# Epsilon as a third statistics triple, interleaved aggregates, and a gated product split into high and low part

## What was changed

Each tile's statistics get nine columns in place of six. GpSimd writes the last three once, at the start: zeros in columns 6 and 7, 128 times epsilon in column 8. `bn_aggr` then reads all nine, and the instruction that added epsilon to the variance is gone; the power reads the variance from `mv`. For the attention output, the product of epsilon and the squared sum is written into column 8 ahead of the statistics. The aggregate of tile t-2 is issued behind the statistics of tile t. In the gated layer the first two matmuls wait for `x2T_hi`, and only the ones behind them for `x2T_lo`.

```diff
-        stats = sb("stats", [P, 4, TILES, 6])
+        stats = sb("stats", [P, 4, TILES, 9])
...
+            nc.gpsimd.memset(stats[:, :, :, 6:8], 0.0).then_inc(eps_ready, 1)
+            nc.gpsimd.memset(stats[:, :, :, 8:9], D * EPS).then_inc(eps_ready, 1)
             pool.wait_ge(zeroed, 4)
...
             def rsqrt(ln, b):
                 pool.wait_ge(var_ready[ln], b + 1)
-                nc.gpsimd.tensor_tensor(rstd[:, ln, tiles(b)], ve[:, ln, tiles(b)], minus_half[:, 0:SIZES[b]],
+                nc.gpsimd.tensor_tensor(rstd[:, ln, tiles(b)], mv[:, ln, tiles(b), 1], minus_half[:, 0:SIZES[b]],
                                         ALU.pow).then_inc(rstd_ready[ln], 1)
...
             def statistics(b, ln, tile):
+                written = []
+
+                def aggregate(t):
+                    dve.wait_ge(chain, written[t])
+                    return nc.vector.bn_aggr(mv[:, ln, T0[b] + t, :], stats[:, ln, T0[b] + t, :])
+
                 for t in range(SIZES[b]):
-                    last = nc.vector.bn_stats(stats[:, ln, T0[b] + t, :], tile(t))
-                link(last)
-                for t in range(SIZES[b]):
-                    last = nc.vector.bn_aggr(mv[:, ln, T0[b] + t, :], stats[:, ln, T0[b] + t, :])
-                link(last)
-
-            def variance(b, ln):
-                nc.vector.tensor_scalar(ve[:, ln, tiles(b)], mv[:, ln, tiles(b), 1], EPS, None, ALU.add).then_inc(var_ready[ln], 1)
+                    nc.vector.bn_stats(stats[:, ln, T0[b] + t, 0:6], tile(t)).then_inc(chain, 1)
+                    links[0] += 1
+                    written.append(links[0])
+                    if t >= 2:
+                        aggregate(t - 2)
+                for t in range(SIZES[b] - 2, SIZES[b]):
+                    last = aggregate(t)
+                last.then_inc(var_ready[ln], 1)
...
             def x_statistics(b):
                 dve.wait_ge(x_loaded[b], 16)
+                if b == 0:
+                    dve.wait_ge(eps_ready, 2)
                 statistics(b, LN_X, lambda t: xs[:, T0[b] + t, :])
-                variance(b, LN_X)
...
             def squared_sums(b):
                 dve.wait_ge(probs_ready, T0[b + 1])
                 s = sums[:, tiles(b)]
-                nc.vector.scalar_tensor_tensor(eps_s2[:, tiles(b)], s, EPS, s, ALU.mult, ALU.mult).then_inc(sums_ready, 1)
+                nc.vector.scalar_tensor_tensor(stats[:, LN_O, tiles(b), 8], s, D * EPS, s, ALU.mult, ALU.mult).then_inc(sums_ready, 1)
 
             def attention_out(b):
                 dve.wait_ge(o_in_psum, G0[b + 1])
+                dve.wait_ge(sums_ready, b + 1)
                 statistics(b, LN_O, lambda t: banks(b).o[:, t * D:(t + 1) * D])
-                dve.wait_ge(sums_ready, b + 1)
-                nc.vector.tensor_tensor(ve[:, LN_O, tiles(b)], mv[:, LN_O, tiles(b), 1], eps_s2[:, tiles(b)], ALU.add).then_inc(var_ready[LN_O], 1)
...
             def last_statistics(t):
                 n = T0[LAST] + t
                 dve.wait_ge(y_in_psum, LAST + t + 1)
-                link(nc.vector.bn_stats(stats[:, LN_Y, n, :], last_bank(t)[:, 0:D]))
-                link(nc.vector.bn_aggr(mv[:, LN_Y, n, :], stats[:, LN_Y, n, :]))
-                nc.vector.tensor_scalar(ve[:, LN_Y, n:n + 1], mv[:, LN_Y, n, 1:2], EPS, None, ALU.add).then_inc(var_ready[LN_Y], 1)
+                link(nc.vector.bn_stats(stats[:, LN_Y, n, 0:6], last_bank(t)[:, 0:D]))
+                nc.vector.bn_aggr(mv[:, LN_Y, n, :], stats[:, LN_Y, n, :]).then_inc(var_ready[LN_Y], 1)
...
-            def up(b, o):
+            def up_high(b, o):
-                pe.wait_ge(x2T_ready, b + 1)
+                pe.wait_ge(x2T_hi_ready, b + 1)
                 if b == 0:
                     pe.wait_ge(w12_rounded, 16)
                     if o == 1:
+                        pe.wait_ge(x2T_ready, 1)
                         wait_copied(pe, GT, 2)
...
-                for bank, ((w_hi, _, x_hi, _),) in groups:
+                for bank, ((w_hi, _, x_hi, _),) in up_groups(b, o):
                     nc.tensor.matmul(bank, w_hi, x_hi, start=True, stop=False)
+
+            def up_low(b, o):
+                groups = up_groups(b, o)
                 slow_branch(0, groups, 0)
+                pe.wait_ge(x2T_ready, b + 1)
                 for bank, ((w_hi, _, _, x_lo),) in groups:
                     last = nc.tensor.matmul(bank, w_hi, x_lo, start=False, stop=True)
                 last.then_inc(up_in_psum, 1)
```

More of the change, by code:

```diff
@@ L90, in sandwich_kernel @@
         y_n = sb("y_n", [P, TB, D])
-        stats = sb("stats", [P, 4, TILES, 6])
+        stats = sb("stats", [P, 4, TILES, 9])
         mv = sb("mv", [P, 4, TILES, 2])
-        ve = sb("ve", [P, 4, TILES])
         rstd = sb("rstd", [P, 4, TILES])
@@ L96, in sandwich_kernel @@
         sums = sb("sums", [P, TILES])
-        eps_s2 = sb("eps_s2", [P, TILES])
         o_shift = sb("o_shift", [P, TILES])
@@ L163, in sandwich_kernel @@
         warm_ready = sem("warm_ready")
-        zeroed, ident_ready = sem("zeroed"), sem("ident_ready")
+        zeroed, ident_ready, eps_ready = sem("zeroed"), sem("ident_ready"), sem("eps_ready")
         qk_summed, qk_ready = sem("qk_summed"), sem("qk_ready")
@@ L322, in rsqrt_last @@
                 pool.wait_ge(var_ready[LN_Y], LAST + t + 1)
-                nc.gpsimd.tensor_tensor(rstd[:, LN_Y, n:n + 1], ve[:, LN_Y, n:n + 1], minus_half[:, 0:1],
+                nc.gpsimd.tensor_tensor(rstd[:, LN_Y, n:n + 1], mv[:, LN_Y, n, 1:2], minus_half[:, 0:1],
                                         ALU.pow).then_inc(rstd_ready[LN_Y], 1)
@@ L691, in x1_block @@
                 statistics(b, LN_X1, lambda t: x1[:, T0[b] + t, :])
-                variance(b, LN_X1)
             def x1_normalised(b):
@@ L727, in y_statistics @@
                 statistics(b, LN_Y, lambda t: A[2][:, t * D:(t + 1) * D])
-                variance(b, LN_Y)
             def y_shifts(b):
@@ L756, in last_statistics @@
                 dve.wait_ge(y_in_psum, LAST + t + 1)
-                link(nc.vector.bn_stats(stats[:, LN_Y, n, :], last_bank(t)[:, 0:D]))
-                link(nc.vector.bn_aggr(mv[:, LN_Y, n, :], stats[:, LN_Y, n, :]))
-                nc.vector.tensor_scalar(ve[:, LN_Y, n:n + 1], mv[:, LN_Y, n, 1:2], EPS, None, ALU.add).then_inc(var_ready[LN_Y], 1)
+                link(nc.vector.bn_stats(stats[:, LN_Y, n, 0:6], last_bank(t)[:, 0:D]))
+                nc.vector.bn_aggr(mv[:, LN_Y, n, :], stats[:, LN_Y, n, :]).then_inc(var_ready[LN_Y], 1)
             def last_centred(t):
                 n = T0[LAST] + t
+                dve.wait_ge(var_ready[LN_Y], LAST + t + 1)
                 nc.vector.tensor_scalar(outs[:, n, :], last_bank(t)[:, 0:D], mv[:, LN_Y, n, 0:1], None, ALU.subtract).then_inc(y_centred, 1)
@@ L1095, in slow_branch, with up_groups @@
                             nc.tensor.matmul(out, w_hi, x_lo, start=False, stop=False, skip_group_check=True)
-            def up(b, o):
+            def up_groups(b, o):
                 w = slice(0, width(b))
-                pe.wait_ge(x2T_ready, b + 1)
+                groups = []
+                for m in range(2):
+                    c = slice(m * HID + o * P, m * HID + (o + 1) * P)
+                    groups.append((up_banks(b, o)[m][:, w], [(w12_hi[:, c], w12_raw[:, c], x2T_hi[:, w], x2T_lo[:, w])]))
+                return groups
+            def up_high(b, o):
+                pe.wait_ge(x2T_hi_ready, b + 1)
                 if b == 0:
@@ L1236, in _ @@
             read_flag(0)
-            up(0, 0)
-            up(0, 1)
+            up_high(0, 0)
+            up_low(0, 0)
+            up_high(0, 1)
+            up_low(0, 1)
             attend(1, 0)
-            up(0, 2)
-            up(0, 3)
+            up_high(0, 2)
+            up_low(0, 2)
+            up_high(0, 3)
+            up_low(0, 3)
             scores(2, 0)
@@ L1256, in _ @@
             probs_transposes(2, 0)
-            up(1, 0)
-            up(1, 1)
+            up_high(1, 0)
+            up_low(1, 0)
+            up_high(1, 1)
+            up_low(1, 1)
             attend(2, 0)
-            up(1, 2)
-            up(1, 3)
+            up_high(1, 2)
+            up_low(1, 2)
+            up_high(1, 3)
+            up_low(1, 3)
             probs_transposes(2, 1)
@@ L1278, in _ @@
             g_projection(3)
-            up(2, 0)
-            up(2, 1)
+            up_high(2, 0)
+            up_low(2, 0)
+            up_high(2, 1)
+            up_low(2, 1)
             scores(3, 0)
@@ L1285, in _ @@
             probs_transposes(3, 0)
-            up(2, 2)
+            up_high(2, 2)
+            up_low(2, 2)
             probs_transposes(3, 1)
-            up(2, 3)
+            up_high(2, 3)
+            up_low(2, 3)
             attend(3, 0)
@@ L1303, in _ @@
             g_projection(4)
-            up(3, 0)
-            up(3, 1)
+            up_high(3, 0)
+            up_low(3, 0)
+            up_high(3, 1)
+            up_low(3, 1)
             scores(4, 0)
```

(18 more changed lines are left out.)

## What the kernel has to compute

```python
def _layernorm(x, axis=-1, eps=1e-05):
    m = jnp.mean(x, axis=axis, keepdims=True)
    v = jnp.var(x, axis=axis, keepdims=True)
    return (x - m) / jnp.sqrt(v + eps)

def attn(x, W_qkv):                      # 128 -> 3 x 128, one head
    q, k, v = split(einsum('bnd,ed->bne', x, W_qkv))
    return softmax(q * 128 ** -0.5 @ k.T) @ v

def ffn(x):                              # weights ternary, a scale for each output row
    h = silu(tlin(x, w1_w, w1_s)) * tlin(x, w2_w, w2_s)     # 128 -> 512
    h = gelu(tlin(h, h1_w, h1_s))                           # 512 -> 512
    h = gelu(tlin(h, h2_w, h2_s))                           # 512 -> 512
    return tlin(h, w3_w, w3_s)                              # 512 -> 128

x = x + _layernorm(attn(_layernorm(x)))
x = x + _layernorm(ffn(_layernorm(x)))
```

## The kernel as it stood

| what | before |
|---|---|
| time, median of 3 runs (lowest to highest) | 133.56 us (133.21 to 133.61) |
| span of the profiled execution | 131.8 us |
| TensorE busy | 124.8 us (95%) |
| VectorE busy | 106.4 us (81%), 360 instructions |
| ScalarE busy | 97.4 us (74%) |
| GpSimd busy | 28.3 us (21%) |
| granted TensorE clock | 1.000 |

### One profiled run, no edit

The page is one execution under the profiler, slowest core; times in us unless marked ns, Lnnn a source line. Parts: engine busy times, 40 slices in busy tenths (PEclk is TensorE's granted clock), DMA queues, the critical chain, the costliest instruction groups (busy, mean ns, idle before and its releaser), DMA issues. The chain is left out here.

```text
span 131.8 us, 2374 instructions
## 1 busy us (share of the span) xinstructions
PE 124.8 (95%) x699; PEld 102.7 (78%) x699; DVE 106.4 (81%) x360; ACT 97.4 (74%) x180; POOL 28.3 (21%) x39
## 2 busy tenths in 40 slices
PE   5999998999899999999999999999999999999980
PEld 4676968889886878887879888888776778789970
DVE  1598699999899998938799999566989973996853
ACT  3237878977899919389999277799991996997520
POOL 4263420035200013400200174210002530000351
PEclk9999999999999999999999999999999999999999
DMA  4899996000200000000000001020000002000012
GB/s 110 261 341 384 385 381 198 0 0 5 82 0 5 0 5 2 0 0 0 5 0 0 0 5 40 2 80 7 0 0 0 0 0 84 1 5 0 2 49 76
DMA packets 5344, 8.28 MB, mean 63 GB/s; under 512 B 464, under 2 KB 2768, under 8 KB 5328
## 3 DMA queue, kind: packets, MB, share of 16 engines
q1 hardware_dynamic: 3984, 5.19, 12.0%
q0 software_dynamic: 1344, 2.88, 6.7%
HBM read 7.02 MB, written 1.05 MB: 61 GB/s over the span
## 5 line engine op out<-in xcount | busy, mean ns | idle before, releaser
L317 POOL TENSOR_TENSOR rstd<-ve,minus_half 128x4 f32<-128x4 f32 (+1 forms) x19 | 18.5, 977 | 92.2 <-DVE ve L680 50.4
L1158 PE MATMUL F<-a_hi,h_hi 128*128 128x512 f32 (+1 forms) x160 | 37.6, 357 | 0.0
L1164 PE MATMUL F<-a_lo,h_hi 128*128 128x512 f32 (+1 forms) x160 | 37.3, 353 | 0.1
L612 DVE TENSOR_TENSOR a_lo<-act_full,a_hi 128x512 fp32r<-128x512 f32 (+1 forms) x52 | 30.0, 604 | 3.7 <-ACT act_full L430 3.4
L438 ACT ACTIVATE a_hi<-F,sc 128x512 fp32r<-128x512 f32 (+1 forms) x35 | 21.2, 627 | 14.5 <-PE F L1164 14.4
L1164 PEld LDWEIGHTS F<-a_lo,h_hi 128*128 128x128 f32 x160 | 26.8, 188 | 5.4 <-DVE a_lo L612 1.1
L1158 PEld LDWEIGHTS F<-a_hi,h_hi 128*128 128x128 f32 x160 | 26.0, 188 | 4.4 <-DVE a_hi L718 0.5
L430 ACT ACTIVATE act_full<-F,sc 128x512 f32<-128x512 f32 (+1 forms) x40 | 23.5, 619 | 1.7 <-PE F L1164 1.7
L710 DVE SCALAR_TENSOR_TENSOR act_full<-F,sc,silu 128x512 f32<-128x512 f32 (+1 forms) x16 | 10.7, 681 | 1.7 <-ACT silu L419 1.4
L1115 PE MATMUL F<-x2T_hi,w_hi 128*128 128x512 f32 (+1 forms) x32 | 10.3, 403 | 0.5 <-DVE x2T_lo L612 0.3
L419 ACT ACTIVATE silu<-F,sc 128x512 f32<-128x512 f32 (+1 forms) x16 | 9.8, 635 | 0.9 <-PE F L1118 0.7
(11 more groups left out here) (155 smaller groups left out, 196.9 us busy)
## 6 DMA issues: line engine op xcount, KB each, us to landing
h_raw<-h SPq DMA_DIRECT2D x2, 1024.0 KB, 9.4
h_hi<-h POOLq DMA_DIRECT2D x2, 1024.0 KB, 8.3
xs<-x SPq DMA_DIRECT2D x3, 256.0 KB, 3.9
out<-outs SPq DMA_DIRECT2D x3, 256.0 KB, 2.2
w_raw<-w SPq DMA_DIRECT2D x1, 512.0 KB, 4.7
w_hi<-w POOLq DMA_DIRECT2D x1, 512.0 KB, 7.2
xs<-x SPq DMA_DIRECT2D x2, 128.0 KB, 7.6
w_raw<-w SPq DMA_DIRECT2D x1, 256.0 KB, 12.5
```

Source lines behind the costliest of these rows:

```text
L317: nc.gpsimd.tensor_tensor(rstd[:, ln, tiles(b)], ve[:, ln, tiles(b)], minus_half[:, 0:SIZES[b]], ALU.pow).then_inc(rstd_ready[ln], 1)
L612: nc.vector.tensor_tensor(dst, full, hi.bitcast(f32), ALU.subtract).then_inc(done, 1)
L1158: nc.tensor.matmul(out, terms[k][0], terms[k][2], start=(k == 0), stop=False)
L1164: last = [nc.tensor.matmul(out, terms[k][0], terms[k][3], start=False, stop=(k == KT - 1)) for out, terms in groups]
```

## On the chip

Run time stayed within half a per cent, down by 0.41%.

| what | after |
|---|---|
| time, median of 15 runs (lowest to highest) | 133.14 us (132.38 to 134.51); before, in the same rounds, 133.56 us (133.21 to 134.09) |
| ratio of after to before | 0.9959, 95% interval 0.9939 to 0.9979 |
| span of the profiled execution | 131.1 us (its own time 133.0 us) |
| VectorE busy | 101.5 us (77%), 339 instructions |
| TensorE / ScalarE / GpSimd busy | 123.2 / 97.2 / 28.5 us |

The kernel is 0.42 us faster by the medians; the ratio and its interval leave out executions in a slower state of the chip, such as the one of 134.51 us, and so the ratio is not exactly the quotient of the two medians. VectorE lost 4.9 us of work and 21 instructions.

A forecast was written before the change was run, and what follows sets the result against it. The prediction took TensorE to bound the kernel between 20.5 and 126 us, leaving head and tail to gain. Terms 0.6 + 0.15 + 0.1 + 0.15 = 1.0 us, of which 0.9 was taken: 132.65 us, range 131.8 to 133.4.

The forecast's parts named there:

- the split of the gated product: First gated product: high matmuls start at x2T_hi, not x2T_lo; worth up to 0.4 us, counted as 0.15 us.
- the 1.0 us that were forecast for them: Whole kernel: sum of head norms 0.6, split 0.15, beyond the head 0.1 and tail 0.15 us.
- 0.1 us beyond the head: Saturated stretch: TensorE's few waits for VectorE, behind x2T_lo and a gate, shrink by 0.1 us beyond the head's gain.
- three norms of block 0: Head, input, attention output and second norm: without the epsilon add each saves about 0.2 us, 0.6 in all.
- the tail: End of kernel: the 0.15 us add leaves in front of each GpSimd power; counted as 0.15 us.
- aggregates between the statistics: All 20 norms: separate waits break VectorE's overlap, 0.1 us each, delaying low parts; end at 134.3 us; slower given 0.09.
- less 0.1: Head: part of its gain lost to in-order queues of VectorE and ScalarE, so 0.9 of 1.0 us taken.

The follow-up runs named there:

- after, again: The changed kernel run once more with no edit, beside the kernel before: 133.24 us (before 133.63), ratio 0.9963 [0.9925, 1.0002].

## Afterwards

### Why the prediction held in its direction and gave twice the gain

The main cause of the measured outcome: the engines finished about 1.4 us earlier, and about 1.0 us of that was lost to an instruction fetch of VectorE that the change, by making VectorE's queue 20 instructions shorter, moved into the flight of the last store. With 20 idle instructions put back at the start of VectorE's queue the changed kernel took 132.27 us instead of 133.24, and the kernel before 133.63. With the queue of the kernel before made 44 idle instructions longer (108 in place of 64), so that a fetch fell at its end, that kernel in turn took 134.54 us instead of 133.59.

The 1.4 us themselves are mostly the missing add of epsilon: with the split of the gated product undone the kernel took 133.23 us against 133.24, and with the aggregates behind all statistics again 132.38 against 132.27. This is by elimination; the add alone was not put back in any run.

The forecast was 132.65 us, 0.9 us faster; 0.4 us were measured. Two misses of opposite sign lie in the difference: the engines gained 0.3 to 0.5 us more than the 1.0 us that were forecast for them, and 1.0 us was lost at the store, for which the forecast had nothing. That the direction held is in part luck: with only the forecast's own 1.0 us on the engines the loss at the store would have left nothing of it.

The stages, in us, from eight traces (each number is a difference of two times in one trace; matmuls are counted from 0 to 698; "release" is where the last wait ends; a fill is one idle instruction of VectorE):

| kernel | matmul 60 to 104 (attention product of block 0 to first gated product) | matmul 104 to 200 (about 20 to 34 us) | matmul 530 to 564 (about 99 to 107 us, the output norm of block 2 and the second norm of block 4 on VectorE) | last matmul to issue of the last store | that issue to the release of the last wait | last of the 16 landings behind the 15th |
|---|---|---|---|---|---|---|
| before | 7.54 | 13.49 | 8.06 | 2.21 | 1.65 | 0.03 |
| before, 64 fills | 7.53 | 13.51 | 8.05 | 2.21 | 1.66 | 0.04 |
| before, 108 fills | 7.53 | 13.44 | 8.05 | 2.21 | 2.71 | 1.04 |
| after | 7.01 | 13.30 | 7.69 | 2.00 | 2.77 | 1.11 |
| after, again | 7.02 | 13.09 | 7.70 | 2.00 | 2.60 | 0.95 |
| after, split undone | 7.02 | 13.04 | 7.67 | 2.00 | 2.72 | 1.07 |
| after, 20 fills | 7.02 | 13.13 | 7.70 | 2.00 | 1.65 | 0.04 |
| after, 20 fills, aggregates behind | 7.13 | 13.24 | 7.76 | 2.00 | 1.65 | 0.04 |

Point by point:

- That the kernel is bound by TensorE in its middle and the gain has to come from head and tail: half right. TensorE is busy 104.4 of 105.5 us there, and was 104.6 before. But I forecast 0.1 us beyond the head and the table shows 0.2 to 0.45 us behind the first gated product and 0.37 us near 100 us. The waits were in the trace, in the weight loads rather than the matmuls: in the stretch 99 to 103 us of the kernel before, TensorE idled 0.9 us ahead of its loads of weights for the low products, 0.6 of it for VectorE's low parts; in the like stretch after the change (97.5 to 101.5 us) it is 0.6 and 0.2. That it is the shorter norms in VectorE's queue that bring the low parts sooner is argued, not shown by a run. This term was mis-sized by 0.5 to 0.7 us.
- That three norms of block 0 save 0.2 us each, 0.6 in all, ahead of the first gated product: 0.52 us measured, and by two norms. Each saved 0.25 (from the statistics to the power it took 0.81 us in place of 1.06 in the first and third), 0.18 by the missing add and 0.07 because the first aggregate no longer waits for the second statistics. But the first one's gain never reached TensorE: the kernel before with 64 idle instructions had its normalised input at 4.82 us and the changed kernel at 4.44 us, and TensorE transposed it at 5.41 us in both, behind its warming matmuls. The 0.39 us by which the first attention product came earlier after than before (12.77 against 13.16 us) are chance of the execution, since the kernel before with 64 idle instructions had them too.
- That the split of the gated product is worth 0.15 us: 0. With the split alone undone the kernel took 133.23 us against 133.24. The forecast took the low part, which the profile named, for the wait that ends last. The first product also waits for a register load of a flag (0.49 us, in the kernel before ending together with the low part), and with the low part no longer waited for, the first weights still came 0.14 us behind that load, as before.
- That the tail saves 0.15 us: 0.21 us from the last matmul to the issue of the last store (2.21 to 2.00), in every trace the same.
- That aggregates between the statistics might break VectorE's overlap, at 0.1 us a norm: they did not. With the aggregates behind all statistics again the kernel took 132.38 us against 132.27. The 134.3 us named for this case were also not worked out from its price: 20 norms at 0.1 us make 2.0 us.
- That the sum of 1.0 us on the engines, less 0.1, reaches the end: this is the step that failed. On the engines the gain was larger, 0.52 + 0.2 to 0.45 + 0.37 + 0.21 = 1.3 to 1.55 us, and the changed kernel with 20 idle instructions is in fact 1.36 us faster than the one before (132.27 against 133.63, measured side by side). The time from the issue of the last store to its landing was taken as given. It grew by 0.95 to 1.12 us (1.65 to between 2.60 and 2.77).

The Trainium skill, in "Runtime: NRT & Kernel Launch" (Instruction fetch mechanics), says that each engine's sequencer drives its own DMA queue and fetches the next page while it executes the current one, in blocks of 16 KiB or 256 instructions, and calls the cost mostly hidden. The traces agree on code fetched by DMA ahead of its use. They differ on the block: VectorE's fetches are 8 KB and lie about 128 instructions apart. And the fetch was not hidden for the store behind it, which it cost 1.0 us. In "DMA: Bandwidth & Descriptors" (Queues, rings and completion order) it says that a DMA engine takes turns between the queue rows that it has work for, switching only when it has drained a whole packet, typically 9 to 17 descriptors, and that row 14 is runtime-internal. The trace agrees as far as it goes: the 8 KB on queue 14 took 380 ns, and the store's nine entries (which the profile calls packets) came behind it without a break.

What stays open: the landing came up to 1.1 us late where the fetch's own packet took 0.38 us; the packets behind it were slower (up to 85 ns in place of 27) and the landing came 0.65 us behind the end of the last packet, where it is 0.35 us in the kernel before. Why, no run shows. Nor was it tried whether removing still more instructions, so that the last fetch is never due, does as well as adding 20.

### What to carry to other kernels

When a change makes an engine's queue shorter or longer, its instruction fetches move. If the last landing of a short kernel is late on one DMA engine only, look in the DMA view of the last microseconds for an instruction packet, and try to move it with a few idle instructions at the start of that engine's queue: here 20 of them were worth 1 us. A releaser in the profile is the semaphore that came last, so a register load that ends at the same time hides behind it; ask what else stands in the queue before splitting a wait. And compare stages, not absolute times, of two traces: the heads of two executions of one kernel differed by 1 us.

### What the runs showed of the hardware

- VectorE's code came in packets of 8 KB, some 128 instructions of its queue apart (in the changed kernel with 68, 181, 317 and 447 begun): with 576 instructions in its queue one came at the end (130.45 us), with 448 too (129.34 us), with 532 and 468 none did (last ones at 101.82 and 122.09 us).
- A fetch of 8 KB in front of the last nine packets of a 64 KB store delayed its completion by 0.95 to 1.11 us in four traces of four.
- An aggregate over nine columns took 170 ns where one over six took 159 ns; a triple of zeros and 128 times epsilon adds epsilon for 11 ns a tile, where the add took 0.17 us a norm, and 0.18 us of the norm's length with its wait.
- Fills of one column began some 28 ns apart on VectorE when they stood in a row (20 in 0.60 us). Of 64 in a row the 62nd began only 0.44 us behind the 61st, and all took 2.3 us; why, no run shows.
- The load of one flag into a register of TensorE took 0.49 us the first time and 0.32 us the second, and the weights that waited for the first came 0.14 us behind its end.
